# A two-layer decoder on one core: from one hand-written order of phases to finer steps with an order for each engine

## The chip, the cores and the metric

The kernel runs on one core of one Trainium2 chip, in one launch. The metric is device time in microseconds (us), the median of several runs. The core has a matrix engine (PE), a vector engine (DVE), a scalar engine with function tables (ACT), a general engine (POOL) and a queue that issues transfers (SP). Each runs its own list of instructions in the order in which it is written; they meet only at semaphores.

## The reference, cut to what matters

Eight sequences of 256 tokens, 128 wide, pass through six residual branches:

```python
x = x + attn(layernorm(x))                 # 16 heads of 8, rotary embedding, full softmax
x = x + cross_attn(layernorm(x), ctx)      # the same with 4 key/value heads, biases, rotary embedding
x = x + tree_ffn(layernorm(x))             # 8 trees of 255 nodes: silu(logits) on the taken path only
x = x + topk_attn(layernorm(x))            # 16 heads: softmax over the 32 largest scores of each row
x = x + entangled_cross_attn(layernorm(x), ctx)   # one head of 128, tanh
x = x + mosa(x) + dense(x)                 # 8 routed heads on 32 chosen tokens each; 8 causal heads of 64
```

The layer norms stand as the reference has them; the last line works on the normalised input of its block. All is float32.

## The kernel before

**How the work is cut.** The work is a set of chains, one per batch b (0 to 7) and kind. `s1` and `s2` are the two attentions of the first layer. `s3` is the tree: 16 chunks of up to 128 nodes, taken as 8 pairs. `s4` prepares the top-k attention, `x` are its 128 units (one head of one batch), `g` the 32 groups that gather four units, `s4t` its tail. `e` is the entangled attention, `r` the router, `d` the dense branch in four pairs of heads, `m` the routed (sparse) branch, whose end stores the batch.

An attention computes queries and keys on PE, rotates them (DVE L897, POOL), splits them into three bf16 parts (ACT L1132, L1135; POOL L664, L669) and stacks these with DMAs that SP issues (L563), since products of three parts replace one float32 product. Then, for each of 16 heads, PE makes the scores (L1465) and DVE their negated maxima (L913). The maxima go the same way into the stack (L579), PE makes the scores again transposed with the maxima in them (L1508), ACT exponentiates (L1198), PE multiplies with v (L1501), ACT copies the output (L1190) and, turned back, keeps it (L1182), DVE takes the reciprocal of the sums (L922), and the projection is added to `X` (L929).

The tree projects a pair of chunks (PE L1534), finds the path on DVE (L940, L955, L961), applies silu on ACT (L1222), multiplies by the path on POOL (L727, one instruction for a pair) and gathers into one held bank (PE L1567); DVE adds it to `X` (L973).

A unit of `x` is a search: PE makes the scores into one of two banks of its own (L1832), and DVE runs four rounds over two tiles of 256 columns: the eight largest (`MAX8`, L1107), then these struck out (`MATCH_REPLACE8` with its small load, L1110). ACT exponentiates the scores and what was left of them (L1380, L1388), POOL negates the maximum (L833) and subtracts the two (L837), and PE turns the result (L1842).

A pair h of the dense branch: PE projects queries and keys in two forms (L1729), DVE multiplies one by the rotary table (L1054), ACT copies the other (L1337), POOL multiplies and adds (L803, L805); PE makes the causal scores (L1721, mask L1723), DVE their maxima (L1049, L1050), ACT the exponentials with their sums (L1332), DVE the reciprocal (L1057), POOL the normalised weights (L811), PE turns them (L1706) and projects values (L1710), then multiplies (L1696); after the four pairs the output is projected (L1737) and added (DVE L1061). The sparse branch has DVE steps at L1075, L1079 and L1088.

**What sets the order.** One string, `ORDER` (L136), has a mark for each phase of each chain. `layer_plan()` (L155) turns it into a list, and `run` (L517) walks the same list on every engine, with one generator per chain that goes to its next `yield`. So all engines follow one order, in units of a phase. A phase of an attention holds 4 heads of scores, or 4 transposed scores with the product of the 4 before and the turned output of the 4 before those; a phase of the tree holds two pairs. A phase of the dense branch holds different stages of neighbouring pairs of heads:

```python
DENSE_PE = (("o", 3, 1), ("t", 2, 2), ("v", 2, 1), ("s", 1, 2), ("A", 0, 1), ("C", 0, 1))
DENSE_DVE = (("nmax", 1, 2), ("r", 0, 1), ("rsum", 1, 1))
DENSE_POOL = (("r", 0, 1), ("p", 1, 1))
```

(name, how many pairs it lags, how many of it), which reads for DVE: maxima of pair h-1, rotation of pair h, reciprocal of pair h-1.

**Banks.** Of PSUM's eight banks a ring of three (`f_ring`) serves all results but the tree's sum (`held`), the scores of the searches (`pS`, two), their turned form (`pT`) and their gathered output (`pOQ`). `share_banks(plan)` deals the three out in the order in which PE's steps stand in the plan; `free(...)` makes PE wait until the result that had the bank before has been read.

Of the kernel before, what the change touches and what calls it, by code (L numbers as in the profile page):

```python
# [1 line left out]

# [12 lines left out]
P = 128  # L15
HALF = P // 2
B = 8
# [57 lines left out]
ATTN_PHASES = 23  # L75
TREE_PHASES = 9
PREP_PHASES = 13
TAIL_PHASES = 3
SPACING = H
STARTS = {"s1": 0, "s2": ATTN_PHASES, "s3": 2 * ATTN_PHASES, "s4": 2 * ATTN_PHASES + TREE_PHASES}  # L80
FIRST_UNIT = STARTS["s4"] + 8
STARTS["s4t"] = FIRST_UNIT + 20
LENGTHS = {"s1": ATTN_PHASES, "s2": ATTN_PHASES, "s3": TREE_PHASES, "s4": PREP_PHASES, "s4t": TAIL_PHASES}
RING = 3


FINAL = (3, 5, 6, 7)
BACK_LENGTHS = {"e": 6, "r": 3, "d": 8, "m": 10}
BACK_PACE = 8
BACK_FROM = STARTS["s1"] + (B - 1) * SPACING + ATTN_PHASES  # L90
CHAINS = ("m", "d", "r", "e", "s4t", "s4", "s3", "s2", "s1")
# [8 lines left out]
def start_of(c, b):  # L100

    if c in STARTS:
        return STARTS[c] + b * SPACING
    if c == "e":
        return max(BACK_FROM + b * BACK_PACE, start_of("s4t", b) + TAIL_PHASES)
    if c == "r":
        return start_of("e", b) + BACK_LENGTHS["e"]
    if c == "d":
        return start_of("r", b) + 2
    searched = max(start_of("r", final_of(b)) + BACK_LENGTHS["r"] + 2, start_of("d", b) + BACK_LENGTHS["d"] - 4)  # L110
    return max(searched, start_of("m", b - 1) + BACK_LENGTHS["m"] // 2) if b else searched


def phases_of(c, b):

    if c in LENGTHS:
        return [(start_of(c, b) + phase, phase) for phase in range(LENGTHS[c])]
    length = BACK_LENGTHS[c] + (2 if c == "r" and b in FINAL else 0)
    each = 2 if c == "m" else 1
    return [(start_of(c, b) + phase // each, phase) for phase in range(length)]  # L120


def unit_steps(n):

    steps = [("x", n + 1, 0)]
    if (n - 7) % 4 == 0:
        steps.append(("g", (n - 7) // 4, 1))
    if (n - 6) % 4 == 0:
        steps.append(("g", (n - 6) // 4, 0))
    steps += [("x", n - 2, 6), ("x", n, 1), ("x", n, 2), ("x", n, 3), ("x", n, 4), ("x", n - 1, 5)]  # L130
    return [step for step in steps if 0 <= step[1] < (UNITS if step[0] == "x" else UNITS // 4)]


ORDER_CHAINS = ('s1', 's2', 's3', 's4', 's4t', 'e', 'r', 'd', 'm')
CODES = [chr(code) for code in range(33, 127) if chr(code) not in "\"\\'"]
ORDER = (  # L136
    "!!!!!!!#!!!!#!!!#$!!!!##!!!!!#+##+++++###$##$+++##+#+#+++#$+#+%##$+$#+#+$,$++$$+$+,$$3$,%$3,3$33,3333;$,,,;;;$,,;,$,,,;$"
    "$%$,l%%$,;;;;;;;m-%,lnop-,&mno---%%%%pq,lr%,%,---,-q,r%%--&-%4l-%m4nop&q-%mno4%pqr4%lrlm4no44pmn4o&plq&4<l-sq-rm-norp%qm"
    "(nopq%&&&lrmn&&&&tl%&&o<rpq<m<no%<sllpq-r-mn-o<<<<<<(pqrmlno&pqltrm&-rnoplmnqso-.-lrp&mq&5l<t.&nopqr5mrnopqmno(lr(pmno(("
    "s.5pq&(q55lrmnol<55rpml.qnopq(((&.(r5mtn&rop&ll(q(mnop(5s(rmnql(opqr(l(m)..nopqr=mn..C..(..lorlpq=.t.m/==snopq.rmnlopq.r"  # L140
    "mnopq=lr.mnl.o/tr.pmn.qlsop..rqm6)r=(nCopqlmC()6n)/t)o6pq66rll66mnopqrm=n)o)))ll//==/p)))q*srrmnopq//m/nlo)p=(===trq(mD6"
    "//))r/*nopql/s)/lm0rnop/qmnop6rqlt/rmlnopq)lr>/mnospmn>opllq0q>>rrm/nopmnoplqq/rmnol0//l/rtpqmno/p>sq>l)r)mnr7opm>)ntoqp"
    "ll)q)0rrmlnopmnq0)s7tor>>>>>Dp>qmn*opqr700ll077mnorD77*l*pmnoE7pq0000rmn*1ql70*****0o0pqs0rm*noplqr0l*m*0?nolpqr0mn?rt0o"
    "lpq*mnospq*rmnopl0q*0rtmnoplq0r*lm?1r88snopmnopq*?lltrqmno?p????*?q81*881rE*8m1rnopql18mn?l8ropmnlopqq1*1K1111sKtl11rrmn"
    "oKpmlqlnopqrmn2roKp8lqK1mn??s@orpq1mnopqrllmKEL@nop1qrr@F@mnoptqlsmt@nopSl1ql1r1mrLnopmno1@llq1Srpmnoq[lrpqm1n9[ostFlpqr"
    "9mnoprqmn2o@r@pqlmn@@oLp9rlqm2slno[r@@pq99l2Lmnopr99mqn9o[ltF22p29qLAG[r@mnrL2[sMopq2lAmnopArMllST222qr2[mnopqTmTAAAAAno"
    "ApqAArlmno[]l2r2pmnqlopt2sqrMmnopqlrlm]2rnolpq]2rm2nopmnop22q]qMllts2rmnopq2MrGmnMNop]rllq]]mUtrnopmn]Uopql^AsArNmqlno^t"
    "NrpmnlHG^NNq:lopqN^H:rrsmnopmnoqUV:p^qrl:::mnloprmq:nollpqrm:nopqr^VmnoOlVVp^t^_strlmqOnopq:lOrmB_BlnopBqHrBVrmnodBB_pOd"
    "OmnqopdOP_dlldsrmWPnopq_qPl_tW_rrmBnopmnoBBpq_ql`lrsmndopqBrBBBmn`topqrPlmnolprqdI`rPddslIWmnopmdeqno`llpqremnopIrmPeqQn"
    "o`elrpeelqmXeer`neopl`tXqmnopseXrfqmn`lQopfqrmfnlorQpqmnloartpQfmafqXstnQfallropfqQXYarffmnopfgagqaYarmnopqYabrgstYJbgYJ"  # L150
    "gJRgggbRgRghbRhRhbhRhbZhhbhhbZhiciicZiiiciiiijcjZjcjZjcjjjjjkckkckkkkkkk"
)


def layer_plan():  # L155

    taken, plan = {}, []
    for code in (CODES.index(mark) for mark in ORDER):
        if code < len(ORDER_CHAINS) * B:
            c, b = ORDER_CHAINS[code // B], code % B  # L160
            key = c, b
# [6 lines left out]
    return plan  # L168


def attn_banks(phase):

    uses = []
    if phase == 1:
        uses += [("xT", 0)]
# [1832 lines left out]
```

## Time and profile before

| | us |
|---|---|
| median of 3 runs | 1531.73 |
| the runs | 1533.59, 1531.73, 1518.45 |
| profiled execution, device time | 1517.49 |
| its span in the trace | 1515.5 |

The span runs from the first to the last instruction in the trace; 2.0 us of the profiled execution's time lie around it. The mean clock granted to PE was 0.817 of full speed. "DVE L913 <- PE L1465" in a list of waits reads: DVE stood idle ahead of line 913 until the named instruction of PE released it. Lines are those of the kernel before. Names of tiles have the prefix `f_`; `f_s_` are those of the attentions, `f_d_` of the dense branch. A record with x4 stands for four instructions in a row, its duration for all of them together.

### The profile page before, as it was taken

The page shows a single profiled execution, that of the slowest core. Times are in us where ns is not written, and L with a number is a line of the kernel's source. Part 1 is how long each engine was busy: PE and PEld are TensorE (multiplying, and loading weights), DVE is VectorE, ACT ScalarE, POOL GpSimd, SP SyncE. Part 2 cuts the span into 40 slices and gives each one's busy share as a digit, 9 for nine tenths or more (in the row PEclk, how much of TensorE's full clock was granted, in tenths as well). Part 3 has the DMA queues.
Part 4 walks back from the last instruction along what each step waited for, and adds up shares of the span by engine and source line. Part 5 has one row for each costly group of instructions (what it writes and reads, how often), then busy time and mean ns, then how long its engine had stood idle before and what let it go on. Part 6 is the DMA issues. An engine that isn't in the chain of part 4 may idle for free.

```text
span 1515.5 us, 25040 instructions
## 1 busy us (share of the span) xinstructions
PE 1146.1 (76%) x7256; PEld 759.3 (50%) x7256; DVE 1172.2 (77%) x4126; ACT 793.4 (52%) x2007; POOL 736.2 (49%) x1562
## 2 busy tenths in 40 slices
PE   1768878877786777687686678787777878889884
PEld 0333634644544443453454456456566656566663
DVE  6353358999999999999999997969688787874230
ACT  0315443856557456556655556566465655554541
POOL 2223544545545553554555646436556645455530
PEclk7759886968779878688878879788879977898986
DMA  5022122010201200120030001001000000000000
GB/s 156 12 36 26 22 40 30 13 23 15 37 5 26 41 8 12 32 25 2 19 99 5 21 3 23 21 3 50 5 1 14 13 1 8 5 8 4 5 4 8
DMA packets 51751, 33.34 MB, mean 22 GB/s; under 512 B 6240, under 2 KB 50016, under 8 KB 51104
## 3 DMA queue, kind: packets, MB, share of 16 engines
q1 hardware_dynamic: 51616, 31.76, 10.6%
q8 instruction: 59, 0.97, 0.3%
q14 instruction: 76, 0.62, 0.1%
HBM read 11.42 MB, written 1.05 MB: 8 GB/s over the span
## 4 chain that ended last, share of the span: by engine, by line
DVE 44%; PE 19%; issue 12%; POOL 12%; ACT 6%; DMA 3%; SPq 2%; POOLq 0%; DVEq 0%; ACTq 0%
DVE f_rest L1110 16%; DVE f_m L1107 15%; DVE f_s_nmax L913 7%; PE f_ring L1721 3%; DMA f_s_ks<-f_s_parts 3%; SPq L563 2%; ACT f_s_pt L1198 2%; POOL f_d_prob L811 1%; POOL f_prob L837 1%; PE f_ring L1729 1%; POOL f_acts L727 1%; PE f_ring L1501 1%; PE f_ring L1465 1%; POOL f_d_c L803 1%; PE f_ring L1456 1%
## 5 line engine op out<-in xcount | busy, mean ns | idle before, releaser
L1110 DVE MATCH_REPLACE8 f_rest<-f_m,f_rest 128x256 f32<-128x256 f32 x768 | 308.2, 409 | 0.0
L1107 DVE MAX8 f_m<-f_rest 128x8 f32<-128x256 f32 x768 | 284.5, 412 | 0.0
L837 POOL TENSOR_TENSOR f_prob<-f_prob,f_prest 128x512 f32<-128x512 f32 x128 | 162.7, 1271 | 208.5 <-ACT f_prest L1388 208.2
L913 DVE TENSOR_REDUCE f_s_nmax<-f_ring 128x2 f32<-128x512 f32 x256 | 155.8, 680 | 35.7 <-PE f_ring L1465 35.5
L1465 PE MATMUL f_ring<-f_s_ks,f_s_qs 72*128 72x256 bf16 x512 | 123.9, 357 | 78.5 <-DMA f_s_ks<-f_s_parts 37.4
L1380 ACT ACTIVATE f_prob<-f_pS,f_negmax 128x256 f32<-128x256 f32 x256 | 108.2, 478 | 110.5 <-POOL f_negmax L833 110.1
L1388 ACT ACTIVATE f_prest<-f_rest,f_negmax 128x256 f32<-128x256 f32 x256 | 116.6, 508 | 52.6 <-DVE f_rest L1110 42.2
L1198 ACT ACTIVATE f_s_pt<-f_ring 128x512 f32<-128x512 f32 x256 | 132.8, 609 | 16.7 <-PE f_ring L1508 15.7
L1842 PE MATMUL f_pT<-ident,f_prob 128*128 128x128 f32 x512 | 96.2, 319 | 53.0 <-POOL f_prob L837 43.6
L1508 PE MATMUL f_ring<-f_s_qs,f_s_ks 99*128 99x256 bf16 x512 | 94.0, 300 | 38.6 <-ACT f_s_oall L1182 12.4
L1465 PEld LDWEIGHTS f_ring<-f_s_ks,f_s_qs 72*128 72x128 bf16 x512 | 38.3, 108 | 158.2 <-DVE f_s_nmax L913 104.7
L1842 PEld LDWEIGHTS f_pT<-ident,f_prob 128*128 128x128 f32 x512 | 69.7, 163 | 73.9 <-POOL f_prob L837 60.4
L1110 DVE MATCH_REPLACE8 f_rest<-f_m,f_pS 128x256 f32<-128x256 f32 x256 | 104.0, 414 | 0.0
L1107 DVE MAX8 f_m<-f_pS 128x8 f32<-128x256 f32 x256 | 96.2, 417 | 0.7 <-PE f_pS L1832 0.2
L1721 PE MATMUL f_ring<-f_d_r 64*128 64x128 f32 x384 | 91.2, 352 | 4.3 <-POOL f_d_r L805 4.0
L803 POOL TENSOR_TENSOR f_d_c<-f_d_c,f_d_rope 128x512 f32<-128x512 f32 x32 | 40.7, 1271 | 108.1 <-ACT f_d_c L1337 108.0
L1501 PE MATMUL f_ring<-f_s_pt,f_s_v 128*32 128x256 f32 x1024 | 83.5, 453 | 11.2 <-ACT f_s_pt L1198 10.0
L1049 DVE TENSOR_REDUCE f_d_nmax<-f_ring 128x1 f32<-128x128 f32 x64 | 18.4, 288 | 94.8 <-PE f_ring L1723 94.7
L1332 ACT ACTIVATE f_d_prob<-f_ring,f_d_nmax 128x128 f32<-128x128 f32 (+1 forms) x128 | 52.6, 418 | 74.6 <-DVE f_d_nmax L1050 74.4
L1394 ACT COPY f_probT<-f_pT 128x512 f32<-128x512 f32 x128 | 75.7, 591 | 30.5 <-PE f_pT L1842 30.2
L1508 PEld LDWEIGHTS f_ring<-f_s_qs,f_s_ks 99*128 99x128 bf16 x512 | 38.2, 103 | 102.6 <-ACT f_s_pt L1198 32.4
L727 POOL TENSOR_TENSOR f_acts<-f_acts,f_path 128x512 f32<-128x512 f32 x64 | 73.3, 1167 | 25.7 <-ACT f_acts L1222 23.9
(286 smaller groups left out, 2642.8 us busy)
## 6 DMA issues: line engine op xcount, KB each, us to landing
f_s_qs<-f_s_parts SPq DMA_DIRECT2D x96, 64.0 KB
f_s_ks<-f_s_parts SPq DMA_DIRECT2D x96, 64.0 KB
f_s_qs<-f_s_parts SPq DMA_DIRECT2D x96, 32.0 KB
f_s_ks<-f_s_parts SPq DMA_DIRECT2D x96, 32.0 KB
f_d_w<-in_dense_w SPq DMA_DIRECT2D x1, 1280.0 KB, 7.1
f_m_w<-in_mosa_w SPq DMA_DIRECT2D x1, 1280.0 KB, 6.7
f_s_w<-in_w SPq DMA_DIRECT2D x3, 384.0 KB, 4.5
f_win<-in_win SPq DMA_DIRECT2D x1, 1024.0 KB, 7.2
```

The source lines that it names most:

```text
L837: pool.tensor_tensor(prob[:, n % 2], prob[:, n % 2], prest[:], ALU.subtract).then_inc(unit["p_made"], 1)
L913: v.tensor_reduce(h.nmax[:, u, :], bank(c, b, "s", u)[:], AX_X, ALU.max, negate=True).then_inc(s["nmax_made"], 1)
L1107: v.max(m8[:, at, qt, rnd, :], src[:, qt, :]).then_inc(chain["topk"], 1)
L1110: ins = v.match_replace(rest[:, at, qt, :], m8[:, at, qt, rnd, :], src[:, qt, :], LOW)
L1198: act.activation(h.pt[:, u % 4], bank(c, b, "t", u)[:], ACT.Exp, scale=DH ** -0.5).then_inc(s["exp_done"], 1)
L1380: ins = act.activation(prob[:, n % 2, qt, :], pS[n % 2][:, qt, :], ACT.Exp, bias=negmax[:, n % 2, qt:qt + 1])
L1388: ins = act.activation(prest[:, qt, :], rest[:, n % 2, qt, :], ACT.Exp, bias=negmax[:, n % 2, qt:qt + 1])
L1465: ins = pe.matmul(bank(c, b, "s", u)[:, qt, :], h.qs[0][0:KROWS, u, qt * P:(qt + 1) * P], h.ks[0][0:KROWS, u, :], start=True, stop=True)
L1501: ins = pe.matmul(bank(c, b, "o", g)[j * COLS:(j + 1) * COLS, 0, :], h.v32[:, kt, u, :], h.pt[:, u % 4, kt, :], start=(kt == 0), stop=(kt ...
L1508: ins = pe.matmul(bank(c, b, "t", u)[:, kt, :], h.ks[0][0:99, u, kt * P:(kt + 1) * P], h.qs[0][0:99, u, :], start=True, stop=True)
L1721: pe.matmul(at[:, kt * P:(kt + 1) * P], d_r[rows, 0, qt * P:(qt + 1) * P], d_r[rows, 1, kt * P:(kt + 1) * P], start=True, stop=(kt < qt))
L1842: ins = pe.transpose(pT[:, kt, qt * P:(qt + 1) * P], prob[:, n % 2, qt, kt * P:(kt + 1) * P], ident[:])
```

## The change

Phases become steps. `STEPS` lists for each kind of chain its steps: one head of scores, one transposed head, one pair of the tree (projection, mask and gather apart), one stage of one dense pair. The generators become functions that are called with the step. Five strings, `ORDERS["sp"]`, `["pool"]`, `["dve"]`, `["act"]` and `["pe"]`, give each engine an order of its own; a mark names a kind of chain and a kind of step, and counting gives the batch and the index. `share_banks` deals the ring out in PE's order, and the numbers that semaphores are compared with (`Steps`) are counted in the order of the engine that raises them.

```diff
-        def run(program):
-
-            steps = {}
-            for c, b, phase in plan:
-                if (c, b) not in steps:
-                    steps[c, b] = program[c](c, b)
-                next(steps[c, b], None)
+        def run(engine, program):
+
+            for c, b, kind, i in order_of(engine):
+                program[c](c, b, kind, i)
```

```diff
+def tree_steps():
+
+    steps = [("norm", 0), ("xT", 0), ("pair", 0), ("count", 0)]
+    for p in range(1, PAIRS + 2):
+        steps += [("pair", p)] if p < PAIRS else []
+        steps += [("mask", p - 1)] if p <= PAIRS else []
+        steps += [("gather", p - 2)] if p >= 2 else []
+    return steps + [("y", 0)]
+
+
+def dense_steps():
+
+    steps = []
+    for h in range(HP + 2):
+        steps += [("turn", h - 1)] if 0 <= h - 1 < HP else []
+        steps += [("s", h), ("rsum", h)] if 0 <= h < HP else []
+        steps += [("o", h - 1)] if 0 <= h - 1 < HP else []
+        steps += [("qk", h + 1)] if h + 1 < HP else []
+    return [("qk", 0)] + steps + [("y", 0)]
```

```diff
+def order_of(engine):
+
+    taken, order = Counter(), []
+    for mark in "".join(ORDERS[engine]):
+        c, kind = STREAMS[CODES.index(mark)]
+        each = [i for k, i in STEPS[c] if k == kind]
+        b, at = divmod(taken[c, kind], len(each))
+        taken[c, kind] += 1
+        order.append((c, FINAL[b] if c == "r" and kind in ("search", "slots") else b, kind, each[at]))
+    return order
```

The dense branch on DVE, as it is after (the operations are the same, the waits ahead of `qk` and `s` on the pair before are added):

```diff
+                def dense(c, b, kind, h):
+                    if kind == "qk":
+                        if b or h:
+                            v.wait_ge(back["d"]["pe"], d_pe("s", b, 2 * h - 1) if h else d_pe("s", b - 1, 2 * HP - 1))
+                        v.wait_ge(back["d"]["pe"], d_pe("A", b, h))
+                        v.tensor_tensor(d_r[:], bank(c, b, "A", h)[:], d_rope[:, 0:2, :], ALU.mult).then_inc(back["d"]["dve"], 1)
+                    if kind == "s":
+                        if b or h:
+                            v.wait_ge(back["d"]["act"], d_act("exp", b, 2 * h - 1) if h else d_act("exp", b - 1, 2 * HP - 1))
...
+                    if kind == "rsum":
+                        v.wait_ge(back["d"]["act"], d_act("exp", b, 2 * h + 1))
+                        v.reciprocal(d_rsum[:], d_sums[:]).then_inc(back["d"]["dve"], 1)
```

The load of the second attention's context, on SP:

```diff
                         if b:
                             sp.wait_ge(s["v_done"], b)
+                            sp.wait_ge(s["qk_done"], 2 * b)
                         sp.dma_start(ctxT[:], ins["ctxT"][:, b * T:(b + 1) * T]).then_inc(ready["ctx_in"], 16)
```

Where the new orders differ most:

- Dense branch on PE: `turn` of pair h-1, `s` of pair h, `o` of pair h-1, `qk` of pair h+1, where a phase before had `o`, `turn`, `s`, `qk` of four neighbouring pairs. On POOL the weights of a pair (L811) come before the rotation of the next (L803, L805); before it was the other way round.
- First tree on PE: pairs 1 to 7 are projected ahead of most gathers. On POOL: masks 0 to 4, a split, mask 5, a split, masks 6 and 7. A silu now waits for the gather four pairs back, counted in pairs.
- Attention on PE: a transposed head of the next group can stand between the last of a group and the group's product.
- The attentions' scores stand on PE in 67 unbroken runs (31 before), the transposed ones in 123 (64 before).
- Guards: about 190 waits are added on DVE, and others on ACT and POOL, where a step may now overtake one that used to stand before it on the same engine. POOL's addition of the output bias to `X` waits for `xn_made`.

No arithmetic instruction is added or taken away; DVE's list has 1084 steps with work in both forms.

## Rows read from the trace of the kernel before

**Rows 1.** Page: busy time, share and instructions of each engine, whole span.

```profile
PE 1146.1 (76%) x7256; PEld 759.3 (50%) x7256; DVE 1172.2 (77%) x4126; ACT 793.4 (52%) x2007; POOL 736.2 (49%) x1562
```

**Rows 2.** Table by stretch; busy us (instructions), clock, DMA share, GB/s.

```profile
0.00:218.00 218.00, 141.81 (x809) 74.17 (x813) 97.58 (x180) 69.04 (x156) 74.65 (x214) 0.77 0.24 48
218.00:850.00 632.00, 476.16 (x3040) 290.10 (x3032) 615.73 (x2236) 374.15 (x877) 318.37 (x726) 0.80 0.14 26
850.00:1360.00 510.00, 406.69 (x2560) 303.37 (x2559) 414.45 (x1585) 288.39 (x784) 282.56 (x532) 0.85 0.04 11
1360.00:1515.50 155.50, 121.40 (x856) 91.70 (x856) 44.44 (x128) 61.83 (x192) 60.64 (x92) 0.84 0.02 5
```

**Rows 3.** Waits of DVE, 0 to 218: total us, times, longest.

```profile
DVE f_s_rsum L922 <- ACT f_s_oall L1182: 32.6, 3, 15.7
DVE f_s_nmax L913 <- PE f_ring L1465: 30.8, 8, 7.8
...
DVE X L973 <- PE f_held L1567: 12.6, 1, 12.6
```

**Rows 4.** Timeline of ACT: start, us, instruction, idle before.

```profile
58.74 0.37 ACT L1190 COPY f_s_oT<-f_ring 128x256 f32<-128x256 f32 x1 [1.27 <-PE f_ring L1501]
...
66.03 0.37 ACT L1190 COPY f_s_oT<-f_ring 128x256 f32<-128x256 f32 x1 [1.16 <-PE f_ring L1501]
```

**Rows 5.** Timeline of POOL in the first tree.

```profile
175.79 1.15 POOL L669 TENSOR_TENSOR f_s_parts<-f_s_rot,f_s_parts 128x512 bf16<-128x512 f32 x1 [2.78 <-ACT f_s_parts L1135]
176.91 4.49 POOL L727 TENSOR_TENSOR f_acts<-f_acts,f_path 128x512 f32<-128x512 f32 x4
183.68 2.27 POOL L727 TENSOR_TENSOR f_acts<-f_acts,f_path 128x512 f32<-128x512 f32 x2 [2.28 <-ACT f_acts L1222]
```

**Rows 6.** DMA issues of SP at L563, 195 to 220: ns min/median/max.

```profile
L563 SPq DMA_DIRECT2D f_s_qs<-f_s_parts x15: 612/613/636, 198.7 to 218.9; - x15
```

**Rows 7.** Waits of DVE, 850 to 1360.

```profile
DVE f_d_nmax L1049 <- PE f_ring L1723: 61.4, 37, 5.6
DVE f_d_r L1054 <- PE f_ring L1729: 11.9, 16, 1.2
DVE f_d_rsum L1057 <- ACT f_d_prob L1332: 8.6, 9, 1.3
```

**Rows 8.** Timeline of DVE: a dense phase, then rounds of a search.

```profile
1275.49 0.29 DVE L1049 TENSOR_REDUCE f_d_nmax<-f_ring 128x1 f32<-128x128 f32 x1 [0.91 <-PE f_ring L1723]
...
1278.47 0.18 DVE L1057 RECIPROCAL f_d_rsum<-f_d_sums 128x4 f32<-128x4 f32 x1 [0.98 <-ACT f_d_prob L1332]
...
1285.76 0.74 DVE L1107 MAX8 f_m<-f_rest 128x8 f32<-128x256 f32 x2
...
1287.20 0.74 DVE L1107 MAX8 f_m<-f_rest 128x8 f32<-128x256 f32 x2
```

**Rows 9.** Waits of DVE, 1360 to 1515.5.

```profile
DVE f_d_nmax L1049 <- PE f_ring L1723: 33.3, 14, 6.6
```

**Rows 10.** Timeline of PE in the tail.

```profile
1441.33 0.48 PE L1721 MATMUL f_ring<-f_d_r 64*128 64x128 f32 x2
...
1450.35 0.88 PE L1696 MATMUL f_ring<-f_d_probT,f_d_vv 128*64 128x128 f32 x12
1451.16 0.87 PE L1706 MATMUL f_ring<-ident,f_d_prob 128*128 128x128 f32 x6
...
1452.41 0.48 PE L1721 MATMUL f_ring<-f_d_r 64*128 64x128 f32 x2
```

**Rows 11.** Timeline of POOL in the tail.

```profile
1446.64 1.26 POOL L803 TENSOR_TENSOR f_d_c<-f_d_c,f_d_rope 128x512 f32<-128x512 f32 x1 [6.67 <-ACT f_d_c L1337]
...
1449.20 1.61 POOL L811 TENSOR_TENSOR f_d_prob<-f_d_prob,f_d_rsum 128x256 f32<-128x256 f32 x2
```

**Rows 12.** Waits of PE, 218 to 1360.

```profile
PE f_ring L1465 <- DVE f_s_nmax L913: 34.0, 39, 5.2
```

**Rows 13.** Groups of instructions of ACT: count, busy us, mean ns, idle before.

```profile
L1380 ACT ACT_TABLE_LOAD x11 | 14.1, 1283 | 0.2
```

More of the change, by code:

```diff
@@ L134 @@
[L134 to L152, printed above, removed]
@@ L241, with __init__ @@
 class Steps:
-    def __init__(self, order):
+    def __init__(self, engine, chain, **names):
+        order = [(name, b, i * each + x) for c, b, kind, i in order_of(engine) if c == chain for name, each in names.get(kind, ()) for x in range(each)]
         self.count = {key: n + 1 for n, key in enumerate(order)}
@@ L844, in _, with idle @@
+                def idle(c, b, kind, i):
+                    pass
+                run("pool", {"s1": attn, "s2": attn, "s3": tree, "s4": prep, "s4t": tail, "e": entangled, "r": route, "d": dense, "m": sparse,
                      "x": search, "g": idle})
@@ L1119, in idle @@
-                def idle(c, b):
-                    yield
-                run({"s1": attn, "s2": attn, "s3": tree, "s4": prep, "s4t": tail, "e": entangled, "r": route, "d": dense, "m": sparse,
+                    if rnd == 0:
+                        v.wait_ge(unit["s_done"], n + 1)
+                        if n >= 2:
+                            v.wait_ge(unit["rest_done"], n - 1)
+                    src = pS[at] if rnd == 0 else rest[:, at]
+                    for qt in range(2):
+                        if rnd == 1 and qt:
+                            v.wait_ge(unit["first_round"], n + 1)
+                        elif rnd:
+                            v.wait_ge(chain["topk"], done + replaced[rnd - 1][qt])
+                        v.max(m8[:, at, qt, rnd, :], src[:, qt, :]).then_inc(chain["topk"], 1)
@@ L1123, in _, with idle @@
+                def idle(c, b, kind, i):
+                    pass
+                run("dve", {"s1": attn, "s2": attn, "s3": tree, "s4": prep, "s4t": tail, "e": entangled, "r": route, "d": dense, "m": sparse,
                      "x": search, "g": idle})
@@ L1410, in _, with idle @@
+                def idle(c, b, kind, i):
+                    pass
+                run("act", {"s1": attn, "s2": attn, "s3": tree, "s4": prep, "s4t": tail, "e": entangled, "r": route, "d": dense, "m": sparse,
                      "x": search, "g": gather})
@@ L1865, in _ @@
-                run({"s1": attn, "s2": attn, "s3": tree, "s4": prep, "s4t": tail, "e": entangled, "r": route, "d": dense, "m": sparse,
+                    if kind == "scores":
+                        half = (2 * b + u // 8) % 3
+                        if u == 0:
+                            pe.wait_ge(s["stacked"], (b + 1) * STACKED["s4"])
+                        if n >= 2:
+                            pe.wait_ge(unit["exp_done"], n - 1)
+                        for qt in range(2):
+                            ins = pe.matmul(pS[n % 2][:, qt, :], h.qs[half][0:KROWS, u % 8, qt * P:(qt + 1) * P], h.ks[half][0:KROWS, u % 8, :],
+                                            start=True, stop=True)
+                        ins.then_inc(unit["s_done"], 1)
@@ L1866, in _ @@
+                run("pe", {"s1": attn, "s2": attn, "s3": tree, "s4": prep, "s4t": tail, "e": entangled, "r": route, "d": dense, "m": sparse,
                      "x": search, "g": gather})
```

2185 lines of the change are left out of this document (1037 added, 1148 removed).

## The prediction

> **What bounds the kernel now.** The page's busy shares come first. No engine is full: VectorE (DVE) is busy for 77% of the span, TensorE (PE) for 76% [rows 1]. So the question is where they idle, and the table by stretch answers it [rows 2]. It is cut at the first search of unit 0 (218 us), where dense phases begin to come thick (850) and at the end of the last search (1360). DVE idles 218 - 97.6 = 120.4 us in the head, 632 - 615.7 = 16.3 in the second stretch, 510 - 414.5 = 95.5 in the third and 155.5 - 44.4 = 111.1 in the tail. The second stretch is bound by DVE's own work (97% busy); in the other three, chains of dependent steps bound, and DVE stands idle for 327 us in them. The change takes no arithmetic away, so a gain can come only out of these 327 us and the 16.3.
>
> Next, what DVE waited for in each. In the head: the row sums behind the exponentials (32.6 us in 3 waits), the score maxima behind PE's scores (30.8 in 8), and a single wait of 12.6 us for the tree's last gather [rows 3]. In the third stretch: 61.4 us in 37 waits for the scores of the dense branch, 11.9 for its projections, 8.6 for its exponentials, together 81.9 of the 95.5 [rows 7]. In the tail again the dense scores, 33.3 us in 14 waits [rows 9].
>
> **The change, part by part.**
>
> *Second stretch.* DVE runs the same 1084 steps in both orders, with the rounds of units 0, 16 and so on to 127 at nearly the same places among them. The term is 0; its bounds are -16, all of DVE's idle time there, and whatever rival 1 costs.
>
> *Head, first tree.* Before, POOL multiplies the pairs of chunks by their path two pairs at a time, the split of a bf16 part stands between, and PE's gathers alternate with projections. The rows show 2.78 us of idle time ahead of the split and 2.28 ahead of the last two multiplications, the latter for a silu [rows 5]. After, PE projects pairs 1 to 7 ahead of the gathers, and POOL's masks 0 to 4 stand together. Both waits can close: 2.28 + 2.78 = 5.1, **-5**. Late next is POOL itself, at 4.49 / 4 = 1.12 us a mask.
>
> *Head, attention alone.* ScalarE (ACT) runs four groups of four exponentials in batch 0 and stops before three of them to copy an output that PE has yet to finish: 1.27, 1.16 and 1.16 us, first and last shown [rows 4]. In the new PE order the next group's scores stand ahead of that product. Of 3 x 1.2 = 3.6 I take 3, for each of two attentions: **-6**. The head's bounds are 0 (the product comes later and the last copy pays) and -24 (a fifth of the 63.4 us of [rows 3], 13, goes as well). The stacking DMAs ahead of unit 0 are issued by SP one after another, 0.613 us each [rows 6], and keep number and place. SP's one moved step, the load of the second attention's context, now waits for the projections as well as for v. Behind it in SP's queue stand stacking DMAs of other batches. I cost it at 0, since rounds of earlier units cover a stack that comes late; without that cover one stack of 12 DMAs is 7.4 us, one of 24 is 14.7. POOL's bias addition moves with a wait for the normalised input, long done there: 0, and nothing but POOL's own queue stands behind it.
>
> *Third stretch, dense beside units.* The main term. A dense phase is one lump on DVE: maxima of pair h-1 (the first waits 0.91 us), rotation of pair h, and the reciprocal, which waits 0.98 us for exponentials that those maxima had just released, with no search round between [rows 8]. After, the three are steps of their own, and in 17 of the 24 phases of batches 0 to 5 at least one round stands between maxima and reciprocal (before, in none). A round is 1287.20 - 1285.76 = 1.44 us [rows 8]. Were idle time replaced in each of the 17, that would be 24.5 us; the waits to be had are 81.9 [rows 7]. I take **-20**: the waits for exponentials hold only 8.6, so most must come from scores that are further along when DVE arrives. The bounds: -60 (three quarters of 81.9), and +10 (the rounds hold up the reciprocal, then POOL's normalisation, then PE's transposes: 7 of 17 rounds felt in full).
>
> *Tail.* The scores of two pairs start on PE at 1441.33 and 1452.41, a period of 11.1 us [rows 10]. In it POOL rotates (two operations, the first at 1446.64 for 1.26 us) and only then normalises the earlier pair, from 1449.20 for 1.61 us [rows 11]; PE's transposes and values start behind that at 1451.16 and end at 1452.41, where the scores begin. In the new POOL order the normalisation comes before the rotation, so 1.61 of it and the 1.25 us of transposes lie beside the projections and the rotation; PE's product of 0.88 us [rows 10] comes into the chain. 11.1 - 1.61 - 1.25 + 0.88 = 9.1, 2.0 less. Six inner periods of batches 6 and 7 make 12; steps of the sparse branch lie between, so **-8** (0 to -25).
>
> *Added waits.* Some 190 on DVE, fewer on ACT and POOL, guard the free order; nearly all are for something long done. In a search every instruction waits on a semaphore already, and a round of two maxima and two replacements takes 1.44 us [rows 8], 0.36 an instruction. As an estimate a bare wait is at most a fifth of that, 0.07, so they cost 0 to 13; I take **+1**. Where one isn't met (maxima of a pair that must wait for the exponentials of the pair before), rounds queue behind it on DVE; that is in the +10 above.
>
> *Table loads.* ACT swaps its table where silu and exp alternate, 29 times in this trace, 11 of them ahead of the search's exp, 1.283 us each [rows 13]. The new ACT order alternates 33 times: 4 x 1.283 = 5.1 us on an engine that is busy for 52% [rows 1]; what covers them is ACT's idle time, and **+2** of it reach DVE (0 to 5). The Trainium skill, "ScalarE: Activation LUTs", section "What ACT_TABLE_LOAD costs", counts a load with the drain before it as some 2.7 us; by that the four would be 10.8. The row doesn't bear that out: before its 11 loads ACT stood idle 0.2 us in all.
>
> **Sum.** -5 -6 -20 -8 +1 +2 = -36. Against the profiled execution's own time (1517.5, its span 1515.5 and 2.0 around it): 1481.5. The median of the three runs is 1531.7, 0.9% above that execution; the ratio 0.976 on it gives 1495. I take the middle, **1488**. All terms at their bounds would be -125 and +28; they won't fall together.
>
> **Rivals.**
>
> 1. *The ring of banks: slower.* Nearly all PE results share three banks in the order of PE's steps, so a step waits until the result three places before it is read. Before, PE stopped 39 times because DVE's maxima had not freed a bank: 34.0 us, 0.87 each, up to 5.2 [rows 12]. The finer PE order lays the attentions' scores out in 67 runs instead of 31. If each of the 36 more ties PE to DVE's queue once more, the 36 us of gain are gone at 1.0 us a run, and slower by over 1% begins at (36 + 15) / 36 = 1.4. At 2 us it is +72 - 36 = +36: 1553 on the execution, 1568 on the median. For it: each engine's order is now cut on its own, and 1.4 is well inside the 5.2 seen. Against it: PE idles in 24% of the span [rows 1], and the mean stop is below 1 us.
> 2. *Idle time only moves: no change.* DVE's idle time is the shadow of the chain through PE, ACT and POOL, and a round put into it pushes the next wait back. Then the third stretch and the tail give nothing and the head its 11, less the 3 added: -8, 1510 and, by the median, 1524. For it: PE is busy for 406.7 of 510 us in the third stretch, hardly less than DVE [rows 2]. Against it: DVE's waits there come 37 times and are short, 1.7 us on average.
> 3. *The dense waits nearly vanish: a larger gain.* 62 of the 81.9, 14 in the tail, 11 in the head, 3 added: -84, that is 1433 and, by the median, 1447; middle 1440. For it: DVE has rounds to run all through the third stretch, as in the second, where it is 97% busy.
>
> **How the numbers follow.** Forecast 0.64, no change 0.17, larger gain 0.10, slower 0.09. The forecast's bounds in terms that vary by themselves reach from about 1455 to 1516; the larger gain takes the low end to 1440, and no change takes the high end to 1530. Faster by over 1% (about what a measurement of this kernel can tell from no change) is 0.64 + 0.10 = 0.74, within 1% 0.17, slower 0.09.
>
> **What the profile after would show.** Right: the first search near 207 instead of 218; in the third stretch DVE idle for some 75 us, with waits for dense scores near 45; the last round near 1330; a period of some 9 us in the tail; 33 table loads; busy times as before. Wrong: PE's waits for banks that DVE's maxima free well above 34 us and a second stretch longer than 632 (rival 1); third stretch and tail as long as before, though their waits carry other names (rival 2). A second stretch that gets shorter by more than 16 us would also break the account, since no term lies there.

## The result, and the profile after

The changed kernel takes 1439.31 us (median of 4 runs, 1429.57 to 1444.5) where the kernel before took 1531.78 beside it: 0.9407 of the time, 95% interval 0.9334 to 0.9479. The direction was forecast, the size was not: 92 us instead of some 44, and 0.7 us below the low end of the range. The interval is 11 us to either side, and the runs below are compared with this 1439. In their sessions the kernel before had medians of 1523 to 1525; by the ratios, what is given below as a distance to the changed kernel would be 3 to 9 us larger. The profiled execution took 1439.46, its span is 1436.6.

The table by stretch of the kernel after, cut at the first search, at 850 us and at the last search, with the columns of [rows 2]:

```profile
0.00:219.50 219.50, 144.81 (x829) 77.82 (x830) 101.20 (x189) 72.60 (x161) 75.95 (x215) 0.83 0.23 48
219.50:850.00 630.50, 472.79 (x2978) 292.59 (x2975) 609.58 (x2190) 368.31 (x856) 309.45 (x701) 0.79 0.13 24
850.00:1290.00 440.00, 378.67 (x2608) 279.15 (x2609) 417.06 (x1620) 290.06 (x805) 291.29 (x554) 0.92 0.06 15
1290.00:1436.60 146.60, 120.61 (x845) 90.72 (x843) 42.66 (x130) 62.27 (x192) 61.08 (x93) 0.84 0.02 6
```

Set against [rows 2], the head is 1.5 us longer, the third stretch 70 shorter (510 to 440) and the tail 8.9 shorter. The first two stretches together are 850 us in both kernels by the way they are cut, so this table can't say whether the second got faster. The first round of unit 77 can, which is the same work in both (before, then after):

```profile
856.26 0.75 DVE L1107 MAX8 f_m<-f_pS 128x8 f32<-128x256 f32 x2
```

```profile
864.58 0.70 DVE L1040 MAX8 f_m<-f_pS 128x8 f32<-128x256 f32 x2
```

From the first search to this round it is 638.1 us before and 645.1 after, 7 us longer; from there to the last search 78 us are gained, with 8.9 in the tail and 1.5 lost in the head: 78.9, the whole difference of the two spans. The third stretch holds nearly all of it. DVE does about the same work there (417.1 us against 414.5) and idles for 23 us instead of 95.5. It is nearly as full as in the second stretch. PE's instructions take 378.7 us for 2608, which was 406.7 for 2560, at a granted clock of 0.92 instead of 0.85.

What DVE waited for in the third stretch (total, times, longest), which answers [rows 7]:

```profile
DVE f_d_nmax L982 <- PE f_ring L1617: 13.2, 18, 1.7
DVE f_d_r L976 <- PE f_ring L1605: 2.6, 6, 0.9
...
DVE f_d_rsum L987 <- ACT f_d_prob L1257: 1.5, 2, 1.0
```

61.4 us for the scores have become 13.2, and 81.9 in all have become 17.3. PE's own waits in the third stretch, first of the kernel before, then of the kernel after (L1749 is the old L1842, L1625 the old L1706, L1615 the old L1721):

```profile
PE f_pT L1842 <- POOL f_prob L837: 25.6, 16, 4.2
PE f_ring L1706 <- POOL f_d_prob L811: 10.3, 9, 2.4
```

```profile
PE f_ring L1615 <- POOL f_d_r L739: 7.9, 8, 2.2
...
PE f_pT L1749 <- POOL f_prob L771: 3.8, 7, 0.8
...
PE f_ring L1625 <- POOL f_d_prob L744: 2.8, 3, 1.2
```

And POOL's waits in the same stretch, before and after (L737 is the old L803, L744 the old L811):

```profile
POOL f_d_c L803 <- ACT f_d_c L1337: 77.6, 17, 9.5
POOL f_prob L837 <- ACT f_prest L1388: 63.9, 30, 4.6
...
POOL f_d_prob L811 <- DVE f_d_rsum L1057: 7.2, 3, 4.0
```

```profile
POOL f_negmax L768 <- DVE f_rest L1043: 38.7, 27, 4.5
POOL f_d_prob L744 <- DVE f_d_rsum L987: 33.5, 13, 5.9
POOL f_prob L771 <- ACT f_prest L1323: 33.0, 24, 3.7
...
POOL f_d_c L737 <- ACT f_d_c L1264: 1.9, 4, 1.2
```

The prediction doesn't use POOL's waits in this stretch. Before, POOL stood for 77.6 us, up to 9.5 at a time, in front of the dense rotation, waiting for ACT's copy. Behind that instruction in POOL's queue were the normalisation of the earlier pair and the negations and subtractions of the searches, and PE waited 10.3 and 25.6 us for the normalisation and the subtractions. After, the wait for the copy is 1.9 us, and POOL waits less in all. The lists alone don't say that the 77.6 us cost anything: the old orders with POOL's swap, below, end them and gain 16 us.

### The profile page after: what moved, and what is told of

It is laid out like the page before. It is cut to its first block, busy times and chain, and to the rows that moved or that the text cites. A ratio compares the mean times of both kernels' runs of the same rounds, so it can differ in the third digit from the quotient of the medians.

```text
span 1436.6 us, 25400 instructions
## 1 busy us (share of the span) xinstructions
PE 1116.9 (78%) x7256; PEld 740.3 (52%) x7256; DVE 1170.5 (81%) x4126; ACT 793.2 (55%) x2011; POOL 737.8 (51%) x1562
## 3 DMA queue, kind: packets, MB, share of 16 engines
q1 hardware_dynamic: 51616, 31.76, 10.9%
## 4 chain that ended last, share of the span: by engine, by line
DVE 34%; PE 29%; POOL 10%; issue 10%; ACT 7%; SPq 4%; DMA 4%; ACTq 0%; POOLq 0%; DVEq 0%
DVE f_rest L1043 12%; DVE f_m L1040 11%; DVE f_s_nmax L846 5%; SPq L509 4%; PE f_ring L1615 4%; PE f_ring L1400 3%; DMA f_s_ks<-f_s_parts 3%; PE f_ring L1434 3%; ACT f_s_pt L1112 2%; POOL f_prob L771 2%; PE f_pT L1749 2%; PE f_ring L1424 2%; PE f_ring L1605 1%; PE f_ring L1393 1%; ACT f_prest L1323 1%
## 5 line engine op out<-in xcount | busy, mean ns | idle before, releaser
L1112 ACT ACTIVATE f_s_pt<-f_ring 128x512 f32<-128x512 f32 x256 | 142.1, 608 | 60.9 <-PE f_ring L1424 50.5
L1424 PE MATMUL f_ring<-f_s_qs,f_s_ks 99*128 99x256 bf16 x512 | 99.0, 311 | 38.9 <-ACT f_s_pt L1112 21.7
L1749 PE MATMUL f_pT<-ident,f_prob 128*128 128x128 f32 x512 | 96.8, 321 | 35.6 <-ACT f_probT L1329 18.2
L1400 PEld LDWEIGHTS f_ring<-f_s_ks,f_s_qs 72*128 72x128 bf16 x512 | 43.0, 114 | 124.4 <-DVE f_s_nmax L846 69.7
L1434 PE MATMUL f_ring<-f_s_pt,f_s_v 128*32 128x256 f32 x1024 | 90.8, 485 | 14.0 <-ACT f_s_pt L1112 12.3
L1749 PEld LDWEIGHTS f_pT<-ident,f_prob 128*128 128x128 f32 x512 | 71.0, 166 | 57.0 <-POOL f_prob L771 34.6
L768 POOL TENSOR_SCALAR f_negmax<-f_m 128x2 f32<-128x2 f32 x128 | 25.5, 199 | 135.2 <-DVE f_rest L1043 132.2
L1424 PEld LDWEIGHTS f_ring<-f_s_qs,f_s_ks 99*128 99x128 bf16 x512 | 43.7, 106 | 84.8 <-ACT f_s_pt L1112 40.7
L1615 PE MATMUL f_ring<-f_d_r 64*128 64x128 f32 x384 | 79.3, 315 | 8.3 <-POOL f_d_r L739 8.1
L744 POOL TENSOR_TENSOR f_d_prob<-f_d_prob,f_d_rsum 128x256 f32<-128x256 f32 x64 | 51.6, 828 | 55.9 <-DVE f_d_rsum L987 55.9
```

Of the source, the lines that this page charges most:

```text
L1112: act.activation(h.pt[:, i % 4], bank(c, b, "t", i)[:], ACT.Exp, scale=DH ** -0.5).then_inc(s["exp_done"], 1)
L1400: ins = pe.matmul(bank(c, b, "s", i)[:, qt, :], h.qs[0][0:KROWS, i, qt * P:(qt + 1) * P], h.ks[0][0:KROWS, i, :], start=True, stop=True)
L1424: ins = pe.matmul(bank(c, b, "t", i)[:, kt, :], h.ks[0][0:99, i, kt * P:(kt + 1) * P], h.qs[0][0:99, i, :], start=True, stop=True)
L1434: ins = pe.matmul(bank(c, b, "o", i)[j * COLS:(j + 1) * COLS, 0, :], h.v32[:, kt, 4 * i + j, :], h.pt[:, j, kt, :], start=(kt == 0), stop= ...
L1615: pe.matmul(at[:, kt * P:(kt + 1) * P], d_r[rows, 0, qt * P:(qt + 1) * P], d_r[rows, 1, kt * P:(kt + 1) * P], start=True, stop=(kt < qt))
L1749: ins = pe.transpose(pT[:, kt, qt * P:(qt + 1) * P], prob[:, n % 2, qt, kt * P:(kt + 1) * P], ident[:])
```

## The experiments

The strings of an order can't be read as a diff, so the edits below are given in names of steps: `d4.s1` is the scores step of pair 1 of batch 4. "Old orders" are the order of the kernel before, written out for each engine in the new program.

**All of the old order, and each half of it.**

```diff
-ORDERS = {five strings of the changed kernel}
+ORDERS = {five strings that spell out the order of the kernel before}
```

> The program of after (its functions, its added waits, a string for each engine), but every string spells out the old order. Theory A (the whole gain comes from where the steps stand; the added waits cost about nothing): within 0.5% of before, 1524 to 1540 us. Rival B (the new way of waiting is itself worth or costs something): more than 8 us away from before; if the 190 waits on DVE cost 0.07 us each, 13 us above it, some 1545.

Measured: 1527.93 us (10 runs), 1.0032 of before, interval 1.0002 to 1.0063. Theory A holds. The functions, the five lists and the added waits cost 0.3%, 4 to 5 us (0 to 10 by the interval), not 13. The row of the third stretch (columns of [rows 2]) shows the old picture, with DVE idle for 97 us:

```profile
850.00:1367.00 517.00, 415.84 (x2579) 310.46 (x2581) 419.73 (x1607) 291.41 (x792) 286.30 (x538) 0.84 0.04 12
```

```diff
 each engine: steps up to the first round of unit 77 in the old order
-             the rest in the old order
+             the rest in the new order
```

> On each engine the old order up to the first round of unit 77 (850 us in the trace of before), and behind it the new one. Theory A (the gain arises behind unit 77, where the dense branch runs beside the searches, and in the tail, and doesn't hang on how the work before was laid out): 70 + 9 us below the old orders, 1445 to 1460. Rival B (the finer steps of the first 850 us put later work into a better state, by running ahead on PE or ACT, and the later stretch only harvests it): less than half of the gain, above 1490.

Measured: 1434.02, ratio 0.9413 (0.9377 to 0.9449). All of the gain, below the range that theory A gave, with the first 850 us laid out as before.

```diff
 each engine: steps up to the first round of unit 77 in the new order
-             the rest in the new order
+             the rest in the old order
```

> The other way round: on each engine the new order up to the first round of unit 77, then the old one. Theory A: no gain, 1520 to 1540, since both traces reach unit 64 at 757 us. Rival B: at least 30 us of gain, below 1500.

Measured: 1533.96, ratio 1.0070 (1.0040 to 1.0099). None of it. The gain is made behind unit 77 and doesn't depend on what was done before. (The first round of unit 64 starts at 764.1 us in the trace of before and at 771.3 in that of after, not both at 757.) The new order of the first part looks like a small loss: from the first search to unit 77 the profiled executions took 638.1, 640.1 and 639.7 us with the old order there (before, old orders, this section's second run) and 645.1 and 644.9 with the new one. The medians point the same way, by 5 to 6 us, but their intervals overlap.

**One engine's order disturbed in the changed kernel.** None of these edits restores an engine's old order as a whole; each moves one kind of step. First DVE's split:

```diff
 DVE: x116.round0  x116.round1
      d4.s1
+     d4.rsum1
      x116.round2
-     d4.rsum1
```

> After, with one thing undone on DVE: the reciprocal of each dense pair stands directly behind the maxima of that pair again, so that no round of a search lies between, in all eight batches. Everything else as in after. Theory A (splitting the lump on DVE, as the prediction had it, carries the third stretch): 17 rounds of 1.44 us no longer cover the wait for the exponentials, about 1 us of waiting comes back in each of some 26 phases, so 20 to 28 us slower than after, 1460 to 1467. Rival B (what DVE waits for is PE's scores, and these come early now because of PE's own order, so that the reciprocal's place hardly counts): less than 8 us slower, below 1447.

Measured: 1466.43, ratio 0.9616 (0.9587 to 0.9645), 27 us above the 1439. Theory A's range. DVE's waits in the third stretch (850 to 1318 here) fit it: 24 waits of 1.2 us for the exponentials, where after had 2. But the edit goes further than undoing. In the old order the rotation of the next pair (0.68 us) stood between maxima and reciprocal of all but the last pair of a batch, here nothing does, and the old trace had only 9 such waits, 8.6 us in all [rows 7]. So 27 us is more than the split can be said to have brought.

```profile
DVE f_d_rsum L987 <- ACT f_d_prob L1257: 28.9, 24, 2.9
DVE f_d_nmax L982 <- PE f_ring L1617: 15.7, 21, 1.7
```

Then the place of the maxima against the scores, from either side:

```diff
 DVE: d3.y
+     d4.s1
      x116.round0  x116.round1
-     d4.s1
```

> After, with the maxima of each dense pair moved up on DVE by as much as two rounds of a search (28 rounds passed in all), the reciprocals where they are. Theory A (the other part of the gain, 48 us fewer waits for PE's scores in the third stretch, is that DVE now comes to the maxima when the scores are there, because its order no longer has them where PE's order has the scores): DVE waits again, 0.7 to 1.44 us for each round passed, 20 to 40 us slower than after, 1459 to 1479. Rival B (PE is so far ahead of DVE now that the place of the maxima doesn't count): less than 8 us, below 1447.

Measured: 1494.55, ratio 0.9791 (0.9763 to 0.9819), 55 us above after and above what theory A gave. The waits for the scores are back at

```profile
DVE f_d_nmax L982 <- PE f_ring L1617: 51.2, 38, 4.3
```

which is 38 us more than in the kernel after. The waits for the projections and the exponentials grew as well, from 2.6 and 1.5 us to 7.8 and 5.5. What makes up the rest of the 55 stays open.

```diff
 PE: m0.s
-    d4.s0
     x114.turn
+    d4.s0
     d4.qk1
```

> After, with PE's scores of the dense pairs moved down behind as many as two steps of searches (18 steps passed, each 0.3 to 0.6 us of PE). Theory A (chains through PE have little room left in the third stretch): 18 x 0.45 = 8 us, half of it or all of it felt, 1443 to 1450. Rival B (room in front of the maxima is large): within 3 us of after.

Measured: 1466.33, ratio 0.9610 (0.9583 to 0.9637), 27 us above after for 18 short steps passed. Both theories fall short: each step passed cost 1.5 us, some three times the 0.45 that the expectation gave it. PE's instructions in the third stretch also took longer, 395.2 us against 378.7, at a granted clock of 0.87 against 0.92, so part of the 27 us may be the clock. DVE waited 24 us more for the scores:

```profile
DVE f_d_nmax L982 <- PE f_ring L1617: 37.6, 30, 4.4
```

Then POOL, in two ways. The first moves the normalisation down:

```diff
 POOL:
-     d4.rsum1
      x116.rest  x117.round0  x117.round1  x117.round2  x117.round3
      d4.qk2
+     d4.rsum1
```

> After, with POOL's old stage order in the dense branch: the rotation of pair h+1 (two operations of 1.26 us) ahead of the normalisation of pair h, in all batches. Theory A (the tail's term of the prediction: 2 us a period, six periods; in the third stretch the transposes come late on PE): 8 to 12 us in the tail and some 5 before, 1450 to 1457. Rival B (the tail is set by other chains, the sparse branch's above all): within 4 us of after.

Measured: 1543.55, ratio 1.0128 (1.0089 to 1.0168). No expectation was near: an edit to one engine's order took away the whole gain and made the kernel 1.3% slower than before. The second moves the rotation up instead, so that the normalisation no longer stands behind steps of searches:

```diff
 POOL:
+     d4.qk2
      d4.rsum1
      x116.rest  x117.round0  x117.round1  x117.round2  x117.round3
-     d4.qk2
```

> After, with POOL's rotation of pair h+1 moved up to directly ahead of the normalisation of pair h (the run before this one had moved the normalisation down behind the rotation, past 1 to 8 steps, and was 104 us slower). Theory C (any rotation ahead of the normalisation delays the transposes by its own 2.5 us and by the wait for ACT's copy): 24 x 2.5 = 60 us in the chain, a little less where there is room, 30 to 60 us slower than after, 1470 to 1500. Rival D (the 104 us came from the distance: what cost was that the normalisation stood behind steps of searches and behind a copy that was far away, not the 2.5 us): under 20 us, 1440 to 1460.

Measured: 1546.97, ratio 1.0174 (1.0145 to 1.0204), 108 us above after. Theory C's 60 us were too few. Of rival D one half is out, the steps of searches; the other, a copy that is far away, is not, since POOL stood in front of that copy longer than in the first form. The waits of PE, POOL and DVE in the third stretch, for the normalisation moved down:

```profile
PE f_ring L1625 <- POOL f_d_prob L744: 59.9, 16, 5.6
```

```profile
POOL f_d_c L737 <- ACT f_d_c L1264: 51.5, 13, 10.5
```

```profile
DVE f_d_nmax L982 <- PE f_ring L1617: 77.6, 32, 6.8
```

and for the rotation moved up:

```profile
PE f_ring L1625 <- POOL f_d_prob L744: 47.6, 14, 5.1
```

```profile
POOL f_d_c L737 <- ACT f_d_c L1264: 91.1, 19, 12.7
```

```profile
DVE f_d_nmax L982 <- PE f_ring L1617: 74.0, 30, 7.9
```

PE stands for 60 and 48 us in front of the transposes (2.8 in after), and POOL for 52 and 91 us in front of a rotation whose input isn't there (1.9 in after), with the normalisation behind it; DVE waits 78 and 74 us for the scores that follow on PE (13.2 in after). That is a chain through four engines, seen on each of them. The third stretch is back at its old length, and the tail grew as well (rotation moved up):

```profile
850.00:1374.00 524.00, 417.27 (x2624) 314.12 (x2623) 423.27 (x1623) 293.36 (x806) 290.63 (x556) 0.84 0.05 13
1374.00:1546.00 172.00, 127.96 (x828) 95.74 (x826) 42.03 (x122) 60.92 (x187) 59.42 (x91) 0.79 0.02 5
```

**One part alone, in the old orders.**

```diff
 DVE: d.s1  d.qk2
-     d.rsum1
      x.round
+     d.rsum1
```

> The old orders, with one part of the change alone: on DVE the reciprocal of a dense pair stands behind the next round of a search, in 23 phases of batches 0 to 5, while PE, ACT and POOL keep the old order. Theory A (the split of DVE's lump is worth its 27 us wherever it is made): 20 to 30 us below the old orders' 1528, 1498 to 1508. Rival B (the split pays only with the other engines' orders behind it: in the old orders DVE waits 7 to 9 us for these exponentials in all, and what it saves there it waits a little later for PE's scores): at most 8 us, 1520 to 1530.

Measured: 1539.54, ratio 1.0083 (1.0054 to 1.0112), 12 us above the old orders (8 by the ratios, whose intervals touch). Rival B, and a little worse than it said. The waits for exponentials are gone, and those for the scores went from 60.5 to 72.9:

```profile
DVE f_d_nmax L982 <- PE f_ring L1617: 72.9, 41, 6.6
```

```diff
 POOL:
+     d.rsum1
      d.qk2
-     d.rsum1
```

> The old orders, with POOL's part of the change alone: in each dense pair the normalisation stands directly ahead of the next pair's rotation (24 swaps of neighbours), PE, DVE and ACT in the old order. Theory C (POOL's old stage order held back PE's transposes and with them the next scores; undoing it in after cost 104 us): a large part of the gain by itself, 30 to 70 us, 1458 to 1498. Rival D (the stage order of POOL and PE belong together: the old PE order takes the transposes a phase later and waited only 10.3 us for the normalised weights in the third stretch, so the swap is worth that at most): 0 to 10 us, 1518 to 1528.

Measured: 1512.19, ratio 0.9936 (0.9901 to 0.9970), 16 us below the old orders, nearer to rival D than to C. The stage order that is worth 104 to 108 us in the changed kernel is worth 16 here, where the two stages are neighbours either way. PE's wait for the normalised weights, 10.6 us in the old orders, is down to 2.0. POOL no longer stands in front of the rotation (78.0 us in the old orders); it stands in front of the normalisation instead, since the two are still one lump, at the place that the shared order gives it:

```profile
POOL f_d_prob L744 <- DVE f_d_rsum L987: 66.2, 19, 7.3
...
POOL f_d_c L737 <- ACT f_d_c L1264: 4.3, 5, 1.4
```

> The old orders with POOL's swap and the reciprocal one round later on DVE, the two parts together. Theory C: more than either alone, below 1490. Rival D: no gain and perhaps a loss as with the later reciprocal alone (1540), 1525 to 1540.

The edits are those of the two runs before, together. Measured: 1546.31, ratio 1.0164 (1.0121 to 1.0208). Rival D: two parts of the change, slower than no part. DVE's wait for the scores is the longest of all runs:

```profile
DVE f_d_nmax L982 <- PE f_ring L1617: 86.1, 43, 8.2
```

**The clock.**

```diff
                         for qt in range(2):
-                            ins = pe.matmul(pS[n % 2][:, qt, :], ...)
+                            for again in range(2 if n >= 77 else 1):
+                                ins = pe.matmul(pS[n % 2][:, qt, :], ...)
```

> The old orders, with PE making the scores of units 77 to 127 twice over, to the same result: 102 matmuls of about 0.3 us more, 31 us of PE work spread over the third stretch, where the old orders had a granted clock of 0.84 and after has 0.92. Theory A (the clock follows from an evenly busy PE and gives little back in time): the clock may rise, the time does not fall, 1528 to 1555. Rival E (the higher clock is itself a large part of the 70 us, since it shortens every step of the chains through PE): clock of the third stretch above 0.88 and a time below 1520.

Measured: 1531.08, ratio 1.0068 (1.0049 to 1.0087), 3 us above the old orders, which is inside the noise. In the third stretch, cut 3 us longer here, PE ran 128 instructions more, and the clock went from 0.84 to 0.85:

```profile
850.00:1370.00 520.00, 424.02 (x2707) 319.69 (x2708) 421.84 (x1613) 293.68 (x798) 285.37 (x538) 0.85 0.04 12
```

So the run doesn't decide about rival E: the clock hardly rose, and nothing is learned of what a higher one would give. The work put in was also less than I had said: PE's busy time in the stretch grew by 8 us, not 31, and that of these scores alone by 11.3 (32.95 us for 206 matmuls against 21.61 for 104).

## Why the prediction was right or wrong

**Which stretches bound, and the second stretch.** Right that nothing was to be gained there: DVE idles for 21 us of 630.5, where it was 16 of 632. The term of 0 was 5 to 7 us too good, as the times up to unit 77 show. Cut at 850 us, the stretch could not have shown it.

**Head, -11: wrong, it was +1.5.** Waits closed as forecast and others opened. In the lone attention ACT no longer stops in front of these copies; it stops in front of the first exponential of a group instead, for PE's product (L1434). Timeline of ACT (start, duration, idle before), first of the kernel before, to be read with [rows 4], then of the kernel after:

```profile
55.41 2.06 ACT L1198 ACTIVATE f_s_pt<-f_ring 128x512 f32<-128x512 f32 x4 [3.91 <-PE f_ring L1508]
...
66.33 2.06 ACT L1198 ACTIVATE f_s_pt<-f_ring 128x512 f32<-128x512 f32 x4
```

```profile
54.94 2.23 ACT L1112 ACTIVATE f_s_pt<-f_ring 128x512 f32<-128x512 f32 x4 [3.50 <-PE f_ring L1424]
...
58.50 0.60 ACT L1112 ACTIVATE f_s_pt<-f_ring 128x512 f32<-128x512 f32 x1 [0.82 <-PE f_ring L1434]
...
65.85 0.60 ACT L1112 ACTIVATE f_s_pt<-f_ring 128x512 f32<-128x512 f32 x1 [0.83 <-PE f_ring L1434]
```

From the first group of exponentials to the last it is 10.91 us, and it was 10.92: nothing of the 3. The second attention of batch 0 ended later (its addition to `X` at 159.50, before at 155.25). PE's new order has scores of the next batch among its steps, which may be why; no run tests it. The tree then took 29.2 us from there instead of 31.95, 2.8 of the 5.1. DVE's waits in the head, for [rows 3]:

```profile
DVE f_s_nmax L846 <- PE f_ring L1400: 37.3, 16, 8.4
DVE f_s_rsum L854 <- ACT f_s_oall L1122: 34.4, 4, 15.1
DVE X L900 <- PE f_held L1490: 10.3, 1, 10.3
```

**Third stretch, -20: the step that failed, it was -70.** (By the work from unit 77 on it was -78.) The failed step is the sizing of this term. It counted only the rounds that come to stand between maxima and reciprocal, 17 x 1.44 = 24.5 us, took less than that, and gave the rest of the 81.9 us no term. In its place the runs showed three things. The split matters, but its 27 us are an upper limit, for the reason given with that run. (The reciprocal that the prediction read, at 1278.47 in [rows 8], is that of the last pair of its batch, with no rotation between. [rows 7] have 9 such waits in the 24 phases, and 15 phases are not among them.) The waits for PE's scores, which the prediction thought "further along" without a price, went from 61.4 to 13.2 us, and where DVE's maxima stand against PE's scores moved the time by 55 and 27 us. And POOL's stage order, priced only in the tail, is needed here: with the rotation ahead, the whole gain is gone.

Needed is not the same as sufficient. POOL's new stage order in the old orders brought 16 us, and with DVE's later reciprocal there was a loss. No run shows a part, or a set of parts smaller than all five lists, that brings the gain; PE's and ACT's new orders were never made or undone by themselves. So which combination makes the 70 us stays open. POOL's 77.6 us in front of the rotation were in the trace of before, but to end them was not the gain either: in the old orders they became 66.2 us in front of the normalisation.

The terms don't add. Disturbed one at a time in the changed kernel, DVE's reciprocal costs 27 us, the maxima's place 55, PE's scores 27, POOL's order 104 to 108, more than twice the gain in all. Two of these, the maxima and PE's scores, are not steps put back but steps moved to a new place. Made one at a time in the old order, the reciprocal gives +12 and POOL's order -16, the two together +18. A reading that fits is that the chain of a pair runs through all four engines and its slowest link sets the pace: mending one link gives little, breaking one can take all. A sum of terms, each from its own wait, was the wrong form for this stretch. Rival 3 (62 of the 81.9 us closed, 1440) was the right case for it, with a chance of 0.10; 64.6 were closed. That its 1440 came out to the microsecond is partly luck: it also had 11 us in the head, which didn't come, and 14 in the tail, of which 8.9 did.

**Tail, -8: right in size, wrong in its reason.** The tail is 8.9 us shorter. But here are the first and last start of the dense scores on PE in batches 6 and 7 (columns as in [rows 10]), before and after:

```profile
1369.30 0.46 PE L1721 MATMUL f_ring<-f_d_r 64*128 64x128 f32 x2
...
1409.76 0.48 PE L1721 MATMUL f_ring<-f_d_r 64*128 64x128 f32 x2
...
1430.48 0.49 PE L1721 MATMUL f_ring<-f_d_r 64*128 64x128 f32 x2
...
1463.28 0.49 PE L1721 MATMUL f_ring<-f_d_r 64*128 64x128 f32 x2
```

```profile
1298.08 0.48 PE L1615 MATMUL f_ring<-f_d_r 64*128 64x128 f32 x2
...
1335.30 0.49 PE L1615 MATMUL f_ring<-f_d_r 64*128 64x128 f32 x2
...
1356.21 0.46 PE L1615 MATMUL f_ring<-f_d_r 64*128 64x128 f32 x2 [0.19 <-POOL f_d_r L739]
...
1388.80 0.48 PE L1615 MATMUL f_ring<-f_d_r 64*128 64x128 f32 x2
```

The three periods of batch 6 take 37.2 us against 40.5, those of batch 7 32.6 against 32.8 (10.0, 9.5 and 13.0, where they were 10.8, 11.1 and 10.9). So the six inner periods, to which the prediction gave 12 us, give 3.5. The other large part is the end behind the last scores, 47.8 us against 52.2, for which the prediction had no term; the last microsecond lies ahead of the first scores. In the old orders POOL's swap, on which the term rests, left the tail at 160.4 us (1358 to the end) against 161.3 (1367 to the end). In the changed kernel its reverse does matter: with the rotation ahead the tail is 164 and 172 us long.

**Added waits, +1, and table loads, +2.** The waits, with the rest of the new program, cost 4 to 5 us with the old orders, inside the bounds. The loads are 33, as counted: 30 of them in three groups (count, busy us, mean ns, idle before), and three single ones.

```profile
L1136 ACT ACT_TABLE_LOAD x16 | 20.5, 1283 | 2.1 <-issue 1.3 <-DVE f_path L870 0.4
...
L1316 ACT ACT_TABLE_LOAD x9 | 11.5, 1283 | 4.9 <-PE f_pT L1749 4.8
...
L1323 ACT ACT_TABLE_LOAD x5 | 6.4, 1283 | 0.1
```

The idle time in front of these 30 is 7.1 us in all, 5.2 of it put down to other engines. So the drain in the figure of the Trainium skill that the prediction weighed ("ScalarE: Activation LUTs", section "What ACT_TABLE_LOAD costs") isn't seen ahead of the loads here either. That section doesn't say on which side of a load the drain lies. Behind the loads none is seen either: in both traces the next instruction of ACT starts 11 to 12 ns after all but two loads. What the four added loads cost in time was not measured by itself.

**Rival 1, the ring of banks.** It didn't come. PE stopped for a bank that DVE's maxima had not freed 26 times for 11.3 us between the first and the last search, where [rows 12] had 39 times and 34.0:

```profile
PE f_ring L1400 <- DVE f_s_nmax L846: 11.3, 26, 1.7
```

Why the stops became shorter (0.43 us on average, before 0.87) stays open. **Rival 2**, that idle time only moves, failed as a forecast: DVE's idle time in the third stretch fell by 73 us. But it is close to what the parts did when made alone in the old orders.

**Open.** How much of the 70 us is the granted clock. PE's instructions took 28 us less in the third stretch than before, and in the runs with a longer stretch they took longer at a lower clock: 378.7 us at 0.92 in after, 392.7 at 0.88 with the reciprocal close, 401.1 at 0.86 with the maxima early, 410.7 at 0.84 with POOL's normalisation moved down. What the two levels of the clock mean for one link: the scores and masks of one pair took 4.49 us on PE where the granted clock was 0.50, the lower level (1.2 GHz; from 1383.70 in the trace of before), and 2.66 us where it was 1.00 (2.4 GHz; from 1398.31). Whether the clock is a cause of the shorter stretch or follows from it, no run shows, since none raised the clock without changing the order. Also open is what finer steps would give in one order shared by all engines, and what PE's and ACT's new orders give by themselves; neither was tried.

## What to carry to other kernels

Where a step runs through several engines, read the waits of every engine on it before sizing a change, back to the one that waits for nothing: an instruction that stands at the head of an in-order queue waiting for its input also holds up everything behind it, and that shows in the lists of the others (POOL in front of the copy for 91 us, PE in front of the transposes for 48, DVE in front of the maxima for 74). But a long wait on one of them is not yet a price: ended by itself, it may move to the next step, as POOL's did. If the parts of a change lie on one such chain, don't add their terms; take what is left when the chain no longer waits (here: DVE nearly full), and give that case the chance that a sum would take from it. And test the parts by undoing them one at a time in the finished version too, since one at a time in the old one they can look worthless or harmful. Such a run says that a part is needed, not how much it brought.

## What the runs showed that was not expected

- Putting POOL's rotation (two operations of 1.3 us) ahead of its normalisation (1.6 us) in each dense pair moved the time by 104 to 108 us in the changed kernel, where one of the two passed 1 to 8 steps, and by 16 in the old orders, where they are neighbours.
- Moving PE's scores behind 18 short steps cost 1.5 us for each step passed, where 0.3 to 0.6 us of PE was expected.
- 102 more matmuls beside the same ones already there added 11.3 us to the busy time of these scores, 0.11 us apiece where the first ones take 0.21, and nothing clear of noise to the whole.
